# Reordering the startup pieces of an attention and expert block

**Profile.** One profiled execution on the slowest core, in us unless ns is written; L12 is line 12 of the kernel. 1 busy time (PEld: TensorE's weight loads), 2 busy tenths in 40 slices (PEclk: granted clock), 3 DMA queues, 4 the chain that ended last, 5 costly groups with the idle time before them and its releaser, 6 DMA issues. The chain is left out here.

```text
span 869.9 us, 20219 instructions
## 1 busy us (share of the span) xinstructions
PE 812.7 (93%) x5472; PEld 487.8 (56%) x5473; DVE 637.6 (73%) x2137; ACT 550.7 (63%) x1244; POOL 292.5 (34%) x547
## 2 busy tenths in 40 slices
PE   8989999999999999999999999379999999999993
PEld 3433333333333333333333348279999999999992
DVE  7899888988898989888888408745555555555552
ACT  4636667766677677767777776146666666666661
POOL 5412333244233432342233322033444444444211
PEclk9979999999999999999999999679999999999997
DMA  6205223321211101111153227820000100110000
GB/s 209 74 8 115 74 82 94 100 92 61 95 57 53 52 33 59 60 45 43 61 173 118 73 78 252 295 96 31 30 31 31 36 30 27 36 32 20 18 18 2
DMA packets 55764, 62.92 MB, mean 72 GB/s; under 512 B 13166, under 2 KB 47366, under 8 KB 55568
## 3 DMA queue, kind: packets, MB, share of 16 engines
q1 hardware_dynamic: 51952, 53.71, 19.4%
q0 software_dynamic: 3744, 8.40, 3.1%
HBM read 36.12 MB, written 9.57 MB: 53 GB/s over the span
## 5 line engine op out<-in xcount | busy, mean ns | idle before, releaser
L1167 ACT ACTIVATE W2s<-bank 128x512 f32<-128x512 f32 (+1 forms) x512 | 257.3, 572 | 115.3 <-PE bank L1067 113.0
L1224 DVE CUSTOM_DVE_ANT_0 room_kv<-bank,causal 128x384 bf16<-128x384 f32 (+3 forms) x512 | 220.5, 486 | 31.2 <-PE bank L1036 29.4
L1067 PE MATMUL bank<-W2s,room_kv 99*128 99x512 bf16 (+3 forms) x768 | 224.7, 330 | 5.5 <-ACT W1s L1167 3.3
L1036 PE MATMUL bank<-room_kv,W2s 96*128 96x512 bf16 (+3 forms) x768 | 218.9, 331 | 4.4 <-DVE R L1195 2.9
L1227 DVE TENSOR_REDUCE MP<-bank 128x1 f32<-128x512 f32 x256 | 162.8, 680 | 12.5 <-PE bank L1036 12.4
L1361 POOL TENSOR_SCALAR_AFFINE_SELECT W2s<-W2s 128x512 f32<-128x512 f32 x96 | 61.0, 636 | 284.4 <-ACT W2s L1167 282.3
L1067 PEld LDWEIGHTS bank<-W2s,room_kv 99*128 99x128 bf16 x768 | 67.6, 97 | 148.4 <-ACT W2s L1167 65.5
L1629 PEld LDWEIGHTS hp<-XNT,LT 128*128 128x128 f32 x1248 | 147.3, 194 | 3.7 <-DVE XNT L1706 1.8
L1629 PE MATMUL hp<-XNT,LT 128*128 128x128 f32 x1248 | 147.7, 277 | 1.4 <-DVE XNT L1706 1.4
L1637 PE MATMUL yp<-W2s,LT 128*128 x624 | 141.2, 379 | 0.7 <-DVE z L1718 0.7
L1084 PE MATMUL bank<-W2s,room_kv 128*32 128x512 f32 (+2 forms) x1152 | 128.6, 531 | 0.2 <-ACT W1s L1153 0.2
(11 more groups left out here) (184 smaller groups left out, 761.8 us busy)
## 6 DMA issues: line engine op xcount, KB each, us to landing
W2s<-W2s SPq DMA_DIRECT2D x160, 64.0 KB, 2.6
W1s<-in_L_ffn_W_dram SPq DMA_DIRECT2D x8, 1024.0 KB, 5.8
W2s<-in_L_ffn_W_dram SPq DMA_DIRECT2D x8, 1024.0 KB, 7.1
Y<-in_L_attn_x_dram SPq DMA_DIRECT2D x8, 512.0 KB, 6.8
Y<-W1s SPq DMA_DIRECT2D x32, 128.0 KB
W1s<-den_rows SPq DMA_DIRECT2D x16, 256.0 KB
LT<-in_L_attn_x_dram SPq DMA_DIRECT2D x8, 512.0 KB, 7.0
x_rows<-LT SPq DMA_DIRECT2D x8, 512.0 KB, 4.2
```

Source lines behind the costliest of these rows:

```text
L1036: last = pe.matmul(bank[:, at:at + w], Q[0:NR, g, i // BW, h, i % BW * P:(i % BW + 1) * P], K[b % 2][0:NR, k * NQ:k * NQ + w], start=True, ...
L1067: last = pe.matmul(dst[:, i, :], K[b % 2][0:KR, j * P:(j + 1) * P], Q[0:KR, g, c, h, off:NQ], start=True, stop=True)
L1167: act.activation(PR[t % RB][:, heads[0]:heads[-1] + 1, off:NQ], unit_of(ST[(NU * n + u) % STB], s), ACT.Exp, scale=SCALE).then_inc(exp_don ...
L1224: op = dve.tensor_tensor_reduce(junk[:, done % 2, at:at + w], src, causal[:, NQ - w:NQ], 1.0, LOWEST, ALU.add, ALU.max, dst)
```

**Timings so far.**

| what | before |
|---|---|
| time, median of 3 | 875.92 us |
| profiled execution: time, span | 871.64 us, 869.9 us |
| TensorE busy | 812.7 us (93%) |
| VectorE busy | 637.6 us (73%) |
| ScalarE busy | 550.7 us (63%) |
| GpSimd busy | 292.5 us (34%) |

**Reference program.**

```
x = x + layernorm(attn(layernorm(x), Wc_down, Wq_up, Wkv_up, Wc_proj))
    # attn: latent = x @ Wc_down; q = latent @ Wq_up; k, v = split(latent @ Wkv_up)
    #       causal softmax(q k^T / 4) @ v, then @ Wc_proj
x = x + layernorm(experts(layernorm(x), centroids, ln_g, ln_b, W1, b1, W2, b2))
    # experts: argmax of x @ centroids^T picks one expert; relu(xn @ W1 + b1) @ W2 + b2
```

**Change tried.** Only the order of calls on four engines changes. On GpSimd `third("k")` goes ahead of `part(3)`, and `part(4)` behind `third("q01")`. On VectorE `centre` moves behind the statistics of block 3, the remainders of k and q00 ahead of the inverse of block 3, and that of q01 ahead of the statistics of block 4. On TensorE `c_turn` goes behind the q01 product. On ScalarE `second("q00")` goes ahead of `latent(2)`, the q01 copy ahead of the root of block 4, and `c_copy` behind `second("q01")`.

```diff
--- before.py
+++ after.py
@@ -432,12 +432,11 @@
                 pool.memset(V[k][:, :, :, :], 1.0).then_inc(ones_set, 1)
                 pool.memset(MP[k][:, :, :], LOWEST).then_inc(ones_set, 1)
             part(2)
+            third("k")
             part(3)
-            third("k")
             third("q00")
-            part(4)
             third("q01")
-            for t in range(5, N1):
+            for t in range(4, N1):
                 part(t)
             third("q10")
             third("q11")
@@ -500,16 +499,16 @@
             inverse(1, 1)
             norm(1)
             statistics(2, 2)
-            centre()
             inverse(2, 2)
             norm(2)
             statistics(3, 0)
+            centre()
+            remainder("k")
+            remainder("q00")
             inverse(3, 0)
             norm(3)
-            remainder("k")
-            remainder("q00")
+            remainder("q01")
             statistics(4, 1)
-            remainder("q01")
             inverse(4, 1)
             norm(4)
             statistics(5, 2)
@@ -594,10 +593,10 @@
             turn(2)
             first("k")
             first("q00")
-            c_turn()
             down(pe, 2)
             turn(3)
             first("q01")
+            c_turn()
             down(pe, 3)
             x_parts(pe, 0)
             turn(4)
@@ -660,13 +659,13 @@
             first("k")
             first("q00")
             second("k")
+            second("q00")
             latent(2, 0)
-            second("q00")
+            turned(3)
+            first("q01")
+            root(4, 1)
+            second("q01")
             c_copy()
-            turned(3)
-            root(4, 1)
-            first("q01")
-            second("q01")
             latent(3, 1)
             x_copy(0)
             turned(4)
```

**Effect.** The kernel now needs 0.6% more time.

The changed kernel takes 877.77 us (median of 20 runs, 875.38 to 881.70) against 872.76 us for the kernel before in the same comparison (20 runs, 870.68 to 876.40). The ratio is 1.006, with a 95% interval of 1.0046 to 1.0075: about 5 us slower. Executions of either kernel spread over some 6 us with the share of time that TensorE spent at the lower clock; the two profiled executions (871.64 and 882.16 us) lie near opposite ends of that, so their spans differ by twice the real change.

The account below looks back on a forecast made before the run. It took the startup as a ring of hand-overs with VectorE tightest, and the main stretch as bound by TensorE. Delays of 0.85 + 1.8 + 0.4, or 3 us, on 875.9 gave 878.9 us, range 874.8 to 883.5.

Parts of the forecast that it names:

- the statistics of block 4: VectorE, startup: they follow the q01 remainder, 1.78 us more, with a root and an inverse (about 0.4 us) in the open.
- the main stretch would pass the delay on: After the startup: the main stretch is bound by TensorE, so the shift of 3 us reaches the end nearly whole.
- the delay of the q01 remainder: VectorE, startup: the q01 product queues behind block 3's transposes, so its remainder starts near 24.9 us, not 24.02; 0.85 us.
- GpSimd's late tile: Block 3: GpSimd's share follows its 1.16 us subtraction for k, ends near 22.7 us; transposes end near 23.1, not 21.74.
- The low clock: TensorE, startup: new gaps near 21 and 27 us could bring a spell at 1.2 GHz, costing some 3 to 5 us.
- The base: Whole kernel: 875.9 us, the time to which the forecast added its 3 us shift.
- The sum of 3 us: Startup: 0.85 + 1.8 + 0.4 us, the delay of block 4 and of the first maximum product.
- The other side: Startup: earlier q01 product and filled gaps win, maxima start 1.7 us earlier, time 874.2 us; chance of faster 0.07.
- The gap of 0.89 us ahead of the inverse of block 3: VectorE, startup: idle time of 0.89 us before the change, which the new order was to fill.

**Why the prediction was right in direction and short in its sum.**

**The measured outcome and its main cause.** The reorder makes the kernel 5 us slower (872.76 to 877.77 us, ratio 1.006) because the startup gets longer: the first product of the row maxima starts at 44.4 us and 43.5 us in two profiles, against 38.25. Two of the moves make nearly all of that. GpSimd's subtractions for k and q01 moved ahead of its tiles of blocks 3 and 4, and by that the subtractions for k and q00 run beside VectorE's normalising of block 3 and the one for q01 beside that of block 4, and slow it; and the statistics of block 4 moved behind the q01 remainder, so they no longer fill VectorE's wait for the q01 copy, 3.5 us in one profile and 2.75 in the other (0.85 before). With both put back and the rest of the change kept, the kernel took 872.69 us (ratio 1.0002, interval 0.9980 to 1.0024) and the product started at 38.61 us. With GpSimd's order alone put back it started at 40.30 us, with the statistics alone at 40.99.

**One alone brings back about half, seen at equal clock.** The medians of those two kernels, 877.64 and 877.20 us, look as if neither edit helped. Time goes with the mean clock that an execution was granted. Taking only executions whose mean clock was 0.972, the medians are 872.88 us before (5 executions, run beside the experiments), 877.08 changed (3), 875.07 with GpSimd's order back (3), 875.38 with the statistics back (3) and 873.17 with both (4). That is +4.2, +2.2, +2.5 and +0.3 us, few executions each. At a mean clock of 0.974 there are more of three of them: 871.63 us before (8 executions), 876.77 changed (12) and 871.83 with both back (3), +5.1 and +0.2 us. In the traces, the first of the 32 copies of an attention result that ScalarE makes is late by 5.3 us in the changed kernel, 1.6 with GpSimd's order back, 3.2 with the statistics back and 0.4 with both.

**Right: slower, through the reordered startup, carried to the end.** The prediction was 878.9 us in a range of 874.8 to 883.5. It said that the main stretch would pass the delay on; it does: the first product of the maxima was 6.1 and 5.3 us late in the two profiles of the changed kernel, the attention copies 5.3 and 5.4 us from the first on, and the median 5.0.

**Right: the statistics of block 4.** Forecast: behind the q01 remainder they and the root and inverse after them stand in the open, 2.2 us. Between the start of the remainder and that of the normalising of block 4 there were 0.81 us before (24.02 to 24.83) and 2.99 us after (27.44 to 30.43), 2.2 us more. The first maximum product came 2.5 us earlier with them alone put back (40.99, against 43.52 in the second profile of the changed kernel), 0.5 us of it because that run had no low clock near 25 us.

**Mis-sized: the delay of the q01 remainder, forecast at 0.85 us.** The remainder is VectorE's step on q01, ahead of the statistics of block 4. It came 3.42 us late (24.02 to 27.44), and 2.55 us in the second profile. The forecast held the transposes of block 3 back by GpSimd's late tile, to about 23.1 us. GpSimd's tile was ready at 22.62 us, as forecast; what came late was VectorE's third, at 23.90 us, since three tiles took 3.00 us instead of the 1.22 that the sum took over from before. The prediction put GpSimd's subtractions on GpSimd's time alone. Holding just the one for q00 back with an extra wait cut the three tiles to 1.88 us, and the first product of the maxima started at 41.84 us. With GpSimd's order put back the remainder started at 24.28 us, 0.3 us late: without the overlap this term would have been smaller than forecast. The parts add up: 0.3 us, 1.8 for the slower tiles and 1.35 for the low clock make the 3.4 us of the first profile, and with 0.5 for the clock the 2.6 of the second. With the 2.2 us of the statistics, block 4 was normalised 5.6 us later (24.83 to 30.43 us) where the forecast had 3.

**The second overlap, at block 4, was not in the sum at all.** It is worth 0.8 us and was not tested by itself. GpSimd's q01 subtraction (30.78 to 31.94 us) runs beside VectorE's tiles of block 4, which take 1.98 us instead of 1.22; with GpSimd's block 4 ahead of the subtraction they take 1.22 us.

**The low clock, named as a risk of 3 to 5 us, was smaller.** The granted clock was 0.50 from 24 to 27 us in one profile of the changed kernel and from 25 to 28 in the other; the q01 product took 1.91 and 1.54 us instead of 1.02, and in the first profile the transposes ahead of it 1.11 instead of 0.65. Before it fell, in the first profile, TensorE had been busy 0.15, 0.69 and 0.05 us in the three microseconds from 21. It is 0.5 to 1.4 us of the startup's 5.3 to 6.1. Whether these gaps bring it each time is open: with the statistics alone put back the same gaps (0.22, 0.62 and 0.12 us busy, and 0.23, 0.62 and 0.12 in the second profile) were followed by a clock of 1.00. Extra products put into these gaps also left it at 1.00, the first maximum product started at 43.35 us, and the time was no shorter (878.27 us).

**The base.** The sum of 3 us was added to 875.9, the median of three runs; the median of 20 is 872.76. The forecast time is closer to the measured one than its sum was: +3 us forecast, +5.0 measured. That 878.9 us lies 1.1 us from 877.77 is luck in part, a base 3.1 us too high beside a sum 2.0 us too short. The chances put "within 0.5%" first (0.53), as a sum of 3 us does; the 0.6% that came had 0.40.

**The other side did not come.** The prediction's way to a faster kernel was an earlier q01 product and VectorE's gaps filled. The q01 product started at 24.86 us instead of 21.58, since it stands behind the transposes of block 3 on TensorE, and these waited for VectorE's tiles. The gap of 0.89 us ahead of the inverse of block 3 was filled, but VectorE now idles elsewhere: 0.56 us ahead of the inverse of block 2 and 0.97 ahead of the remainder of k. Nor did moving the centring away from GpSimd's filling of memory gain its 1.1 us, as VectorE's tiles of block 2 now run beside the end of that filling and take 2.04 us instead of 1.22:

```profile
13.06 2.04 DVE L368 TENSOR_SCALAR W1s<-Y,x_mv,x_rs 128x256 f32<-128x256 f32 x3
```

None of this did harm: with GpSimd's order and the statistics put back the moved centring was kept, and the time was that of before.

**What to carry to other kernels.**

When work moves between two engines' lists, look not only at who waits for whom but at what then runs at the same moment: beside a GpSimd subtraction a VectorE `tensor_scalar` took 1.65 us instead of 0.4, and a wait that kept this pair apart let the first product of the maxima start 1.7 us earlier than in one profile of the changed kernel and 2.5 than in the other, 0.5 and 1.35 us of it being the clock's. Work without a new dependency, such as the statistics of the next block, belongs ahead of an instruction that must wait for a chain through three engines. And where executions differ by more than the change, compare them at equal granted clock, which leaves out what a change does to the clock itself, and read the shift at one instruction of the main stretch.

**What the runs showed of the hardware.**

VectorE's instructions on its three tiles of block 3 in the changed kernel (min/median/max ns, first and last start):

```profile
L368 DVE TENSOR_SCALAR W1s<-Y,x_mv,x_rs x3: 703/806/1646, 20.9 to 22.2; 128x256 f32<-128x256 f32 x3
```

Beside a GpSimd tile that was started 0.07 us after VectorE's first, they take 400, 414 and 569 ns. Started while a GpSimd subtraction runs (20.16 to 21.31 us), the first takes 806 and the second, beside GpSimd's own tile (21.30 to 22.62 us), 703; the third takes 1646, from 22.25 to 23.90 us, and ends 0.16 us after GpSimd's subtraction for q00 (22.60 to 23.74). With that subtraction held back until they were done, the third took 526. The subtraction is what slows it, though by the record it starts 0.35 us after VectorE's instruction. The same is seen in the kernel before: there the last step of the centring, on 8x256 elements, took 1440 ns beside GpSimd's filling of memory at 12.6 us, and 342 ns in the changed kernel, where it ran alone.

The Trainium skill, "SBUF — State Buffer", section "Who interferes with whom", says that VectorE's `tensor_scalar` can run in a mode that takes the pair of ports it shares with GpSimd, and that the one that issues first holds the pair for its whole instruction while the other is blocked. The trace agrees for the first tile of block 3: GpSimd's subtraction had run since 20.16 us when it started at 20.89, and it took twice its time. It does not agree on the order for the other two that lost most: by the recorded starts VectorE was first, by 0.35 us for the third tile of block 3 and by 0.02 us for the second of block 4 (30.76 us, 1.33 us long), and it was the one that was stretched. That it is these ports was not tested by itself.

TensorE's clock also fell where TensorE was dense: 0.51 from 109 to 112 us with 3.00 of 3.00 us busy. The ScalarE copies after that place are 1.6 us later against the kernel before than those ahead of it. Such stretches came at different places in different executions (338 us in another profile of the same kernel, where the copies again fall back by 1.6 us). The 6 us by which executions of one kernel differ go with the mean clock: for the kernel before the median is 870.91 us at 0.976 (11 executions) and 876.17 at 0.968 (7).
